# Ternary feed-forward rebuilt around diagonal matmuls, with its weight preparation and the last keys and values moved to other stages

**Profiler page.** One profiled execution on the slowest core, in us unless ns is written; L12 is line 12 of the kernel. 1 busy time (PEld: TensorE's weight loads), 2 busy tenths in 40 slices (PEclk: granted clock), 3 DMA queues, 4 the chain that ended last, 5 costly groups with the idle time before them and its releaser, 6 DMA issues. The chain is left out here.

```text
span 1336.0 us, 22823 instructions
## 1 busy us (share of the span) xinstructions
PE 1138.5 (85%) x8403; PEld 820.3 (61%) x8403; DVE 633.3 (47%) x1892; ACT 472.6 (35%) x1339; POOL 237.5 (18%) x297
## 2 busy tenths in 40 slices
PE   5989898999999999862776799956999948976998
PEld 3877344555555555542444577746999935655997
DVE  3532661445544555457887488843222242332222
ACT  1211002344335443422554489921222214631221
POOL 2133123000000000005111122111222224311222
PEclk9988899999999999865999799967999976987999
DMA  8423000000000000000000333246989610029992
GB/s 244 121 116 117 0 1 22 12 13 12 12 1 12 12 1 0 1 4 19 24 23 23 92 78 78 62 148 265 329 313 320 211 62 1 2 69 360 330 330 65
DMA packets 30943, 130.43 MB, mean 98 GB/s; under 512 B 5585, under 2 KB 10841, under 8 KB 25265
## 3 DMA queue, kind: packets, MB, share of 16 engines
q1 hardware_dynamic: 27026, 117.96, 25.7%
q0 software_dynamic: 3808, 11.01, 2.9%
HBM read 121.91 MB, written 7.05 MB: 97 GB/s over the span
## 5 line engine op out<-in xcount | busy, mean ns | idle before, releaser
L2286 PEld LDWEIGHTS psum<-XT,gu 128*128 128x128 f32 x1540 | 180.5, 195 | 3.5 <-issue 1.9
L2286 PE MATMUL psum<-XT,gu 128*128 128x128 f32 x1540 | 180.9, 278 | 1.1 <-ACT XT L2474 1.1
L1232 ACT ACTIVATE A<-psum,neg_max 100x361 f32<-100x361 f32 x128 | 72.0, 563 | 193.5 <-DVE neg_max L1151 193.5
L2441 DVE TENSOR_TENSOR H<-G,psum 128x256 f32<-128x256 f32 x70 | 29.5, 421 | 185.9 <-ACT G L2486 185.9
L2321 PE MATMUL psum<-wd,H 128*128 128x256 f32 x420 | 96.5, 380 | 0.0
L1144 DVE COPY V<-psum 121x512 f32<-121x512 f32 x48 | 33.2, 692 | 125.4 <-PE psum L1057 125.4
L199 POOL TENSOR_TENSOR norm_rstd<-norm_mv,minus_half 100x1 f32<-100x1 f32 x56 | 32.3, 576 | 336.7 <-DVE norm_mv L192 333.6
L1057 PE MATMUL psum<-Wv,ctT 128*121 128x512 f32 x192 | 90.3, 597 | 0.0
L2486 ACT ACTIVATE G<-psum 128x256 f32<-128x256 f32 x70 | 26.8, 383 | 177.4 <-PE psum L2286 177.4
L1049 PE MATMUL psum<-ctT,Wk 128*128 128x361 f32 x256 | 88.6, 473 | 0.0
L1078 PEld LDWEIGHTS psum<-ident,A 100*121 100x121 f32 x384 | 58.0, 198 | 49.4 <-DVE A L1160 28.0
(11 more groups left out here) (343 smaller groups left out, 2124.2 us busy)
## 6 DMA issues: line engine op xcount, KB each, us to landing
gu<-in_gu SPq DMA_DIRECT2D x35, 1408.0 KB, 8.8
wd<-in_down SPq DMA_DIRECT2D x35, 768.0 KB, 7.5
ctT<-in_ctT SPq DMA_DIRECT2D x32, 363.0 KB, 3.1
V<-in_ctv SPq DMA_DIRECT2D x8, 726.0 KB
ctk<-in_ctk SPq DMA_DIRECT2D x8, 363.0 KB
We<-in_We SPq DMA_DIRECT2D x1, 2048.0 KB
w<-in_w SPq DMA_DIRECT2D x2, 1024.0 KB, 13.1
rows_dram<-N SPq DMA_DIRECT2D x2, 800.0 KB
```

The costliest lines, as they stand in the source:

```text
L1232: act.activation(A[n % 4][:, 0:KV], ps[n % 4][0:S, 0:KV], ACT.Exp, bias=neg_max[:, n % 4:n % 4 + 1], accum_out=total[:, n % 4:n % 4 + 1]). ...
L2286: ins = pe.matmul(out, weights[:, k, :], XT[t % 2][:, k, :], start=k == 0, stop=k == KD - 1)
```

**Old kernel.**

| | us |
|---|---|
| runs | 1343.99, 1336.91, 1353.29 (median 1343.99) |
| profiled execution, its own time | 1337.78 |
| its span | 1336.0 |
| PE busy | 1138.5 (85%) |
| DVE busy | 633.3 (47%) |
| ACT busy | 472.6 (35%) |
| POOL busy | 237.5 (18%) |
| mean granted TensorE clock | 0.914 |

**Reference program.**

```python
def act_quant(x):
    scale = 127.0 / jnp.clip(jnp.max(jnp.abs(x), axis=-1, keepdims=True), 1e-05)
    return jnp.clip(jnp.round(x * scale), -128, 127) / scale
def weight_quant(w):
    scale = 1.0 / jnp.clip(jnp.mean(jnp.abs(w)), 1e-05)
    return jnp.clip(jnp.round(w * scale), -1, 1) / scale
# layer 1, feed-forward: 256 -> 1024 -> 256
h = bit_linear(x, w1)                     # act_quant(x) @ weight_quant(w1).T
h = depthwise_conv1d(h, conv_w, conv_b)   # three taps along the 100 tokens, padding 1
h = jax.nn.silu(h)
y = bit_linear(h, w2)
# layer 3, attention: keys and values of the context, which depend on no layer
kh = ctx @ Wk + bk
vh = ctx @ Wv + bv
```

**Patch.**

- The absolute sums of `w1` and `w2` (ScalarE), their rounding and the split of the bias (VectorE, 31 steps) are made in `head64_attention`, one step per pair of heads; the largest value of each token follows each batch's norm there.
- The convolution becomes matmuls: for each 128 channels and each tap, the shifted activations are multiplied by a diagonal matrix of that tap's weights and summed in PSUM, on top of the bias (three bf16 rows against ones). The result comes out as tokens x channels, so the transpose before the quantisation falls away. Batches are spread over iterations: projection of batch i, convolution of i - 1, transpose back of i - 2, back projection of i - 3.
- The keys and values of the third layer are made in `routed_ffn_2`: five batches among the routing steps, three after the last tile. Their context lies in two of the four expert buffers.
- `sim_attention` holds six of its `ctk` buffers in place of eight; the loads of the weights and their places in SBUF follow the stages.

```diff
 (head64_attention)
+        part_ready, bias_zeroed, prepared = (st.event() for _ in range(3))
 (TensorE, in the loop over pairs)
+                    if p == 11:
+                        pe.wait_ge(part_ready.sem, 8)
+                        unit_free(pe, ("w",))
+                        pe.matmul(unit(("w",))[:, 0:8], core.ones[:, :], part[:, :], start=True,
+                                  stop=True).then_inc(unit_psum.sem, 1)
 (VectorE)
+                def prepare(n):
+                    if n < 24:
+                        t = ternary_part(n // 3)
+                        if n % 3 == 0:
+                            ins = dve.tensor_scalar(t, t, winv[:, n // 12:n // 12 + 1], MAGIC, ALU.mult, ALU.add)
+                        elif n % 3 == 1:
+                            ins = dve.tensor_scalar(t, t, MAGIC - 1, MAGIC + 1, ALU.max, ALU.min)
+                        else:
+                            ins = dve.tensor_scalar(ternary_out(n // 3), t, MAGIC, None, ALU.subtract)
...
+                    ins.then_inc(prepared.sem, 1)
+                    dve.wait_ge(prepared.sem, n + 1)
+                def largest(b):
+                    dve.wait_ge(norm.n_ready.sem, b + 1)
+                    dve.tensor_reduce(core.am[:, b:b + 1], N[:, b, :], AX.X, ALU.max, apply_absolute_value=True)
...
+                    if 13 <= p < 44:
+                        prepare(p - 13)
...
+                    if p >= PB and m == 6:
+                        largest(b - 1)
 (ScalarE)
+                    if 2 <= p < 10:
+                        if p > 2:
+                            act.wait_ge(part_ready.sem, p - 2)
+                        act.activation(spare[:, :], ternary_part(p - 2), ACT.Abs,
+                                       accum_out=part[:, p - 2:p - 1]).then_inc(part_ready.sem, 1)

 (ternary_ffn, TensorE)
+                def convolve(b):
+                    for u in range(2):
+                        pe.wait_ge(hp_ready.sem, 2 * b + u + 1)
+                        if b >= 1:
+                            pe.wait_ge(silu_ready.sem, 2 * b + u - 1)
...
+                        pe.matmul(ps[2 + u][0:S, :], core.ones_b[0:96, 0:S], bias3[:, 512 * u:512 * (u + 1)], start=True,
+                                  stop=False)
+                        for t in range(4 * u, 4 * u + 4):
+                            for j in range(3):
+                                ins = pe.matmul(ps[2 + u][0:S, (t % 4) * P:(t % 4 + 1) * P], HP[b % 2][:, t, j:j + S],
+                                                diag[:, j, t, :], start=False, stop=t % 4 == 3 and j == 2)
+                        ins.then_inc(conv_psum.sem, 1)
+                def project_back(b):
+                    pe.wait_ge(q2t_ready.sem, b + 1)
+                    if b >= 1:
+                        pe.wait_ge(x_ready.sem, b)
+                    for t in range(HT):
+                        ins = pe.matmul(ps[5][0:S, 0:D], Q2T[b % 2][:, t, :], w2q[:, t, :], start=t == 0, stop=t == HT - 1)
+                    ins.then_inc(y_psum.sem, 1)
...
+                for i in range(NB + 3):
+                    if i < NB:
+                        project(i)
+                    if i >= 3:
+                        project_back(i - 3)
+                    if i + 1 < NB:
+                        turn(i + 1)
+                    if 1 <= i <= NB:
+                        convolve(i - 1)
+                    if 2 <= i <= NB + 1:
+                        turn_back(i - 2)
+                    if i >= 5:
...
+                        norm.turn(pe, i - 5, ps[7])
 (ternary_ffn, VectorE)
+                def numbers(b):
+                    a, h = am2[b % 2], H[b % 2]
+                    for u in range(2):
+                        dve.wait_ge(silu_ready.sem, 2 * b + u + 1)
+                        dve.tensor_reduce(a[:, u:u + 1], h[:, 512 * u:512 * (u + 1)], AX.X, ALU.max,
+                                          apply_absolute_value=True).then_inc(amax_ready.sem, 1)
...
+                    dve.tensor_scalar(tmp2[:, :], h[:, :], a[:, 3:4], MAGIC, ALU.mult, ALU.add).then_inc(tmp2_ready.sem, 1)
...
+                    dve.tensor_scalar(Q2[b % 2][:, :], tmp2[:, :], MAGIC, 127.0, ALU.subtract, ALU.min).then_inc(q2_ready.sem, 1)
...
+                def add(b):
+                    dve.wait_ge(y_psum.sem, b + 1)
+                    dve.scalar_tensor_tensor(X[:, b, :], ps[5][0:S, 0:D], out_scale[:, b:b + 1], X[:, b, :], ALU.mult,
+                                             ALU.add).then_inc(x_ready.sem, 1)
+                    dve.wait_ge(x_ready.sem, b + 1)
+                    norm.begin(dve, chain, b)
...
+                    if i < NB:
+                        scaled(i)
+                    if i + 2 < NB:
+                        quantise(i + 2)
+                    if 1 <= i <= NB:
+                        numbers(i - 1)
+                    if i >= 3:
+                        add(i - 3)

 (routed_ffn; FRONT, CONTEXTS are 5 and 8 in routed_ffn_2, 0 in routed_ffn_3)
+        FRONT, CONTEXTS = (5, NB) if top == 2 else (0, 0)
 (SyncE, ahead of and between the loads of the expert weights)
+                for b in range(FRONT):
+                    sp.dma_start(ctT[b], io["ctT"][b:b + 1]).then_inc(ctx_loaded[b].sem, 16)
                 for t in range(TN):
                     e = t
+                    if t in (2, 3) and FRONT:
+                        sp.wait_ge(ctx_psum.sem, 4 * (3, FRONT)[t - 2])
...
+                for b in range(FRONT, CONTEXTS):
+                    if b == FRONT:
+                        sp.wait_ge(duo_psum.sem, 3 * (TN - 2))
+                    sp.dma_start(ctT[b], io["ctT"][b:b + 1]).then_inc(ctx_loaded[b].sem, 16)
 (TensorE; context(n) is the same matmuls as before, a quarter of a batch)
                 ins.then_inc(l_psum.sem, 1)
+                for n in range(0, FRONT and 8):
+                    context(n)
                 pe.wait_ge(picks_ready.sem, 1)
...
                 ins.then_inc(counts_psum.sem, 1)
+                for n in range(8, FRONT and 16):
+                    context(n)
                 pe.wait_ge(in_tile_ready.sem, 3)
...
+                for n in range(16, 4 * FRONT):
+                    context(n)
                 turn(0)
...
+                for n in range(4 * FRONT, 4 * CONTEXTS):
+                    context(n)
                 if norm:
```

More of the change, by code:

```diff
@@ L229, in sim_attention @@
     STEPS = NB + 3
+    NK = 6
     W1, W2, W3 = 0, KD, 2 * KD
@@ L232, in sim_attention @@
         ctT = [st.sb(f"ctT{b}", [P, KD, KVP]) for b in range(NB)]
-        ctk = [st.sb(f"ctk{b}", [KT, NKT, D]) for b in range(NB)]
+        ctk = [st.sb(f"ctk{b}", [KT, NKT, D]) for b in range(NK)]
         EW = [st.sb(f"EW{j}", [P, KD, S]) for j in range(2)]
@@ L714, in _ @@
                 core.load(sp, "ternary", io)
+                core.load(sp, "taps", io)
                 core.load(sp, "routers", io)
-                core.load(sp, "context", io)
                 core.load(sp, "heads16", io)
@@ L1271, in ternary_ffn @@
     HT = 8
+    w1q, w2q, bias3, wmean, am = core.w1q, core.w2q, core.bias3, core.wmean, core.am
+    conv_w = core.weights["conv_w"]
     with Stage(core) as st:
[L1273 to L1278, removed]
+        scale, inv = st.sb("scale", [S, NB]), st.sb("inv", [S, NB])
+        diag = st.sb("diag", [P, 3, HT, P])
         tmp = st.sb("tmp", [S, D])
@@ L1282, in ternary_ffn @@
         inv_rows = st.sb("inv_rows", [P, T])
-        HP = st.sb("HP", [P, HT, S + 2])
-        C = [st.sb(f"C{j}", [P, HT, S]) for j in range(2)]
+        HP = [st.sb(f"HP{j}", [P, HT, S + 2]) for j in range(2)]
+        H = [st.sb(f"H{j}", [S, 1024]) for j in range(2)]
+        am2 = [st.sb(f"am2{j}", [S, 4]) for j in range(2)]
+        out_scale = st.sb("out_scale", [S, NB])
         tmp2 = st.sb("tmp2", [S, 1024])
-        Q2 = st.sb("Q2", [S, 1024], BF16)
+        Q2 = [st.sb(f"Q2{j}", [S, 1024], BF16) for j in range(2)]
         Q2T = [st.sb(f"Q2T{j}", [P, HT, S], BF16) for j in range(2)]
[L1288 to L1296, removed]
-        norm = Norm(st)
[L1298 to L1304, removed]
+        own, pads, inv_ready, rows_psum, rows_ready = (st.event() for _ in range(5))
+        q_ready, qt_psum, qt_ready, h_psum, hp_ready = (st.event() for _ in range(5))
+        conv_psum, silu_ready, amax_ready, tmp2_ready, q2_ready = (st.event() for _ in range(5))
+        q2t_psum, q2t_ready, y_psum, x_ready = (st.event() for _ in range(4))
+        taps_act, taps_pool = st.event(), st.event()
+        norm = Norm(st)
         with st.block() as block:
@@ L1308, in _ @@
             def _(sp):
[L1309 to L1315, removed]
+                core.load(sp, "context", io)
             @block.gpsimd
             def _(pool):
-                st.clear(pool)
[L1320 to L1324, removed]
+                for j in range(2):
+                    pool.memset(HP[j][:, :, 0:1], 0.0).then_inc(pads.sem, 1)
```

(142 more changed lines are left out.)

239 lines of the change are left out of this document (101 added, 138 removed).

**Predicted.** The prediction took VectorE to bound the ternary stage, which would fall from 138 to 86 us. 52 less, minus 2 for weight steps and 2 for contexts, gave 48 us less: 1344 to 1296 us, range 1278 to 1314.

**After the run.** New time over old: 0.9866, so faster.

| | before | changed |
|---|---|---|
| median of 20 executions, us | 1344.11 | 1335.08 |
| lowest to highest, us | 1336.91 to 1355.16 | 1317.17 to 1340.70 |
| ratio to before (95% interval) | | 0.9866 (0.9842 to 0.9891) |

By the ratio the changed kernel takes 0.9866 x 1344.11 = 1326 us, 18 us less; 48 were forecast. The ratio compares the executions within 1.5% of the fastest of their kernel (11 of the changed kernel's 20, all 20 of before); by the medians of all 20 the gain is 9 us. The profiled execution of the changed kernel (1340.4 us) is one of its longest: its mean TensorE clock was 0.907, against 0.924 to 0.929 in the five executions of 1317 to 1322 us. The profiled one of before was among its shorter ones. So stages are compared here and not the two spans, and a part of the stage differences is the clock of that one execution.

A forecast was written before the change was run, and what follows sets the result against it.

The forecast's parts named there:

- VectorE bounds the old stage: Ternary stage before the change: VectorE bounds it, one batch per 13.69 us, some 138 us in all.
- its prologue of 27.5 us: Ternary stage: preparing weights, row maxima and first projection takes 27.5 us and mostly goes into the 64-wide stage.
- a loop of number chain, addition, back projection and convolution: New ternary stage: this loop ties TensorE and VectorE, so about 9 us per batch, not 6.7.
- 24 convolution matmuls at 144 ns: Ternary stage: the taps become 24 f32 matmuls per batch on TensorE, 3.5 us a batch.
- the way to a slower kernel: Ternary loop at half clock near 14 us a batch, contexts and weight steps 45 us together: 1362 us; slower chance 0.02.
- Start and end of the stage: New ternary stage: 12 us until the first convolution is done and a tail of 11 us.
- 2 us for the moved contexts: Routed stage: five batches go where TensorE was little busy, three behind the last tile; 2 us on the path.
- 2 us for the weight steps: 64-wide stage: VectorE is about half idle behind TensorE, so the moved prologue work is allowed 2 us there.
- The rival: Ternary loop, set for the experiments: wait and matmuls do not matter by themselves, the clock alone took the time; no chance given.

**Why the prediction was wrong.**

The forecast was 1296 us (1278 to 1314), 48 less than before; the time fell by 1.34%, 18 us, to 1326 us. The main cause of the missing 30 us is the period of the new loop in the ternary stage, which took 113.8 us where 86 were forecast. In that loop the convolution feeds VectorE's number chain, and at the end of the chain stands the residual addition of an older batch; TensorE's program puts the back projection, which waits for this addition, ahead of the next convolution. TensorE stood idle 3.0 to 3.7 us in every later period, and a batch took 11.0 us at the full clock and up to 13.8 otherwise. With only the back projection moved behind the convolution the kernel took 1298.2 us, and the convolution returned after 7.9 us.

- **That VectorE bounds the old stage and that its prologue of 27.5 us goes: the prologue became 9.2 us and the stage 30.6 us shorter.** VectorE's bound fits the trace (busy 34.3 of 42 us), but no run isolates it. The old stage was taken as 138 us and was 144.4; by luck that hid 6 us of the miss.
- **That a loop of number chain, addition, back projection and convolution sets the period: right, and its size was wrong.** Nine us were forecast. At the full clock the loop is 5.6 us of convolution, 4.2 to the back projection and 1.1 to the next convolution: 11.0.
- **The step that failed: 24 convolution matmuls at 144 ns, 3.5 us a batch.** The price came from a row of f32 transposes of the same shape, which leave one record each. An f32 matmul leaves two. At the full clock the 24 took 2 x 2.62 = 5.2 us, and the missing 1.7 us are most of the 2.0 us between 9 and 11.0. In bf16 the same matmuls left one record of 56 ns each; the convolution became 3.9 us shorter, the period 3.8 us, and that kernel took 1297.4 us, although the wait stayed. So either half of the loop, the wait or the matmul price, was worth nearly the whole missing gain of 30 us; both changes together were not tried. The old trace had a better row: the f32 matmuls of the keys, 32 in the code, left 64 records of 23.7 us in all, from which an estimate for 24 matmuls of 128 columns is 6.3 us at mixed clocks.
- **The half clock was thought of only as the way to a slower kernel.** In the wait or right behind it the clock fell, and the next half convolution took 4.45 instead of 2.78 us. With ten extra matmuls put into the wait, periods stayed at 11.0 us and the stage was 9 us shorter (100.1 against 109.2); the unchanged loop took 105.2 us in one other execution, so the clock is 5 to 9 us.
- **Start and end of the stage were too short too:** the first convolution was done 20.6 us into the stage, not 12, in part since its first matmuls ran at the half clock (4.82 us for the first half instead of 2.78); the tail was about 14 us, not 11.
- **2 us for the moved contexts: wrong, 9 us.** TensorE took its matmuls in program order: VectorE had the picks ready 12.5 us after the router's first matmul, as before, but two batches of contexts stood ahead of the matmul that counts them. It came 7.8 us later, the first tile 11 us later. The clock gave back 2.4 us in the tiles, as forecast in kind. Without these contexts the routed stage took 221.6 us instead of 230.7. The three contexts behind the last tile were free: 28.3 us from the last tile to the next stage, against 27.9.
- **2 us for the weight steps: wrong, 5.2 us.** VectorE was taken as half idle. But in pairs without value copies its chain (maximum, a wait for the exponential, scaling, next maximum) sets the period, and a step ahead of the maximum adds all of its time: 4.01 us a pair instead of 3.54. Without the steps the stretch went back from 186.3 to 181.1 us. The forecast's way to a slower kernel named these two costs, at 45 us together; they were 14.
- **A clock effect behind the stage was not forecast.** The softmax stage, untouched, took 157.6 us instead of 144.9, with 62 us at the half clock instead of 24; the other runs with an f32 convolution had 153.5 to 157.6. The rest of the 64-wide stage's 9 us lies mostly in its last batch, also at the half clock (24.8 us for four pairs in the two profiles of the changed kernel, 22.0 before, 20.6 in four of the runs). What sets the clock there is open: keeping TensorE at work in the ternary loop hardly helped (154.3 us), while the bf16 convolution, which leaves TensorE idlest, gave 145.0.

The rival, that the clock alone took the time, accounts for 5 to 9 of the 28 us that moving the back projection gave back in the stage; with the loop at the full clock in both, the order made 19.3 us.

The totals of three runs do not show what their stages show: the extra matmuls in the wait (ratio 0.9850), leaving out the contexts (0.9870) and leaving out the weight steps (0.9876) moved the whole time less than its scatter, so those 9, 9 and 5 us stand on the traces alone.

**What to carry to other kernels.**

Price a matmul by a row with its own kind of operation and type, and check its records against the count in the code: a transpose of the same shape left one record here, an f32 matmul two of about the same length (144 and 2 x 139 ns, at mixed clocks). When a pipeline is spread over iterations, follow each engine's order for the one wait that ties a late step of an old batch to an early step of the next; moving it behind independent work gave some 25 us of the kernel's time for two lines. An engine that is half idle on average can still be the chain that sets the period: a small step put ahead of it cost 0.47 us in each such pair here, and the 31 steps 5.2 us.

**What the runs showed of the hardware.**

TensorE was busy for 54.67 of 58 us at the start of the softmax stage, and the granted clock there was 0.56, mostly its lower level of 1.2 GHz; it stayed low for some 61 us. From 800 to 860 us, later in the same stage, TensorE was busy for 19.2 to 19.6 of every 20 us, and the clock was 1.00. In the ternary loop with the extra matmuls (90.22 of 100 us busy) it was 0.93. The Trainium skill's page "TensorE: Matmul & The Clock Gate" says, under "What's actually happening", that activity releases the throttle; at the start of the softmax stage the busy time that a profile shows did not release it, so that busy time alone does not tell the clock. What kept the clock down there was not tried.
